# Who copies and who scales the attention's projections: from VectorE out of PSUM to ScalarE and GpSimd

## The chip, the cores and the metric

The kernel runs on one core of a Trainium2 chip. The metric is the device time of one execution in microseconds (us). A run of a kernel is one such time; medians of several runs are given, and one execution is profiled.

## What is computed

Input x is 16 sequences of 1024 tokens with 256 features. Three stages follow each other: half a mixture-of-experts layer, an attention, and another half layer of the same weights.

```python
x = x + 0.5 * ffn(layernorm(x))
x = x + attn(layernorm(x))
x = x + 0.5 * ffn(layernorm(x))
# attn:
q, k, v = x @ W_q, x @ W_k, x @ W_v
latent = (k + v) @ W_down_kv
k_rec, v_rec = latent @ W_up_k, latent @ W_up_v      # 16 heads of 16
scores = (q_h @ k_rec_h.T) / sqrt(256)
scores = scores * exp(-0.01 * abs(t_q - t_k))
out = softmax(scores) @ v_rec_h
return concat(out) @ W_o
# ffn: 8 experts, the top 2 of a router; silu(x @ gate) * (x @ up) @ down, weighted
```

The decay exp(-0.01 |t_q - t_k|) is a product of a factor of the query's time and one of the key's, in one of two signs according to which of the two is later. So each query and each key is stored twice: multiplied by a decay that falls with time and by one that rises. All sums are float32, the attention's scores are made of float32 numbers cut into three bfloat16 parts.

## The kernel before

The kernel is written for the five engines by hand. Each engine runs its own stream of instructions in order; semaphores tie them. `Attention` is the middle stage. `Attention.order` (L1344) yields one list of items, the plan, and the methods `sync`, `tensor`, `scalar`, `vector` and `gpsimd` each walk through the whole plan and issue what their engine has to do for an item. The place of an item in the plan is therefore its place in the queue of each engine that serves it.

The unit of the attention is a pair of heads, eight pairs for each of the 16 sequences (the code calls a sequence a batch, b), 128 pairs. A pair has eight steps. In a step TensorE makes four score tiles of 128x512 of the coming pair into a ring of four PSUM banks, from which VectorE takes maxima (`at_mx`, L2059; on the diagonal `at_Sd`, L2054), and four transposed score tiles of the current pair (L1757, and L1761 for the diagonal) into a ring of three banks, from which ScalarE takes exponentials into `at_P` (L1977). An item `W` then weighs the values with the exponentials of the step before (L1911). At the end of a pair VectorE makes `at_m` (L2068), and GpSimd subtracts it from the diagonal (`sub`, L2300), which needs that maximum.

Between the steps the plan strews the work for the coming batch. `unit_order` (L1470) has the projections: for each batch a `latent` item and eight of `project`, numbered 0 to 7, four of queries and four of keys (128 features by 512 tokens each). A projection goes as follows.

- `project`: TensorE multiplies (L1806 for queries, L1809 for keys, with two matmuls of `values` at L1815 beside it) into a bank of the score ring, and VectorE multiplies that bank twice, by each decay, into `qs` (L2159), and gives the bank back.
- `cast` 0: ScalarE casts `qs` to bfloat16 into `pt` (L1949). `rest` 0: GpSimd subtracts that part from `qs` (L2260; in batch 0 VectorE, L2031). `cast` 1 and `rest` 1 do so again for the second and third parts.
- `send`: SyncE writes the parts to DRAM, from where `stack` loads them head by head.

From batch 2 on an item stands in the next step wherever `unit_order` has a `None`: a cast 0 one step after its project, its rest one step later, and so on, six steps for a projection. In the first 48 steps, where batch 1 is made, the plan moves on twice a step: there project and cast 0 of one projection stand in the same step, the cast behind the project. Batch 0 is made ahead of the steps.

Beside that GpSimd gathers and adds the expert outputs for the next batch (`gather` L2221, two DMAs each; `add` L2229 and L2231; only up to batch 15), centres rows for the normalisation (`center` L2253) and for the router of the next layer (`r_center` L2281), and places rows for it (`r_place` L2293). In the plan of a steady batch the items that GpSimd serves ahead of project 4 are a gather, a `sub` and rest 1 of projection 3; ahead of project 5 `sub`, `r_center` and a gather; ahead of project 6 `r_place`, an `add` and rest 1 of projection 5; ahead of project 7 `r_place` and `r_center`. VectorE also works for the router; its instruction at L2116 adds a constant to two variances.

Two rings of signals carry the banks: `s_filled` and `s_read` for the score ring (index z, four banks), `filled` and `taken` for the ring of three (index a). `number` (L1534) counts the items of both.

Of the kernel before, what the change touches and what calls it, by code (L numbers as in the profile page):

```python
# [20 lines left out]
B = 16  # L21
# [1240 lines left out]
class Attention:  # L1262
# [4 lines left out]
    def __init__(self, nc, sig, x0, ys, tables, x1, x2, parts, mdram, xs, routes, cst, w, begin):  # L1267
# [12 lines left out]
        self.XR, self.xT, self.lat = sb("XR", [128, 8, D]), sb("xT", [128, 2, S]), sb("lat", [128, 512])  # L1280
        self.qs = sb("qs", [128, 2, 2, 512])
        self.pt = sb("pt", [128, 2, 3, 2, 512], BF16)
# [49 lines left out]
        self.filled, self.taken = sig.new("a_filled", len(self.unit)), sig.new("a_taken", len(self.unit))  # L1332
        self.s_filled, self.s_read = sig.new("a_s_filled", 34 * NPAIR + 20 * B), sig.new("a_s_read", 34 * NPAIR + 20 * B)
        self.shifted = sig.new("a_shifted", 2 * NPAIR)
# [199 lines left out]
    def number(self):  # L1534

        self.unit, self.s_unit, z = {}, {}, 0
        for item in self.plan:
            if item[0] in ("project", "mturn", "norm", "out", "r_logits", "r_rank"):
                self.s_unit[item] = z
                z += 1  # L1540
            if item[0] == "step" and item[1]:
                z += 4
                self.s_unit["scores", *item[1]] = z - 1
            if item[0] in ("weight", "turn", "latent", "values", "oturn", "r_turn"):
                self.unit[item] = len(self.unit)
            if item[0] == "step" and item[2]:
                p, kb = item[2]
                for hh in (1, 0):
                    for qh in range(2):
                        self.unit["T", p, kb, hh, qh] = len(self.unit)  # L1550
# [34 lines left out]
    def turned_read(self, b):  # L1585

        return self.s_full("project", b, 3 if b else 5)

# [146 lines left out]
    def tensor(self, e, w, ps, bank):  # L1735
# [28 lines left out]
        for item in self.plan:  # L1764
# [31 lines left out]
            if kind == "project":  # L1796
                b, i = at
                keys, hf, ch = self.projection(b, i)
                sl = slice(512 * ch, 512 * ch + 512)
                w.wait_ge(*self.s_read.at(z - 3))  # L1800
                of = bank[z % 4]
                z += 1
                if not keys:
# [3 lines left out]
                else:  # L1807
                    w.wait_ge(*self.result("latent", b))
                    ins = e.matmul(of, self.wuk[DL * ch:DL * ch + DL, 128 * hf:128 * hf + 128], self.lat[DL * ch:DL * ch + DL, :], start=True, stop=True)  # L1809
                    if b:  # L1810
# [6 lines left out]
                        last.then_inc(self.filled.sem, 1)  # L1817
                ins.then_inc(self.s_filled.sem, 1)
            if kind == "values":
# [96 lines left out]
    def scalar(self, e, w, ps, bank):  # L1916
# [3 lines left out]
        for item in self.plan:  # L1920
# [17 lines left out]
            if kind == "latent":  # L1938
                b = at[0]
                if b:  # L1940
                    w.wait_ge(*self.full("values", b - 1, self.last_values(b - 1)))
                    w.wait_ge(*self.s_full("project", b - 1, 7))
                e.activation(self.lat[:], of, ACT.Copy).then_inc(self.taken.sem, 1)
            if kind == "cast":
                b, i, c = at
                j = 8 * b + i
                w.wait_ge(*(self.part_lo.at(self.part_at(b, i, 0) + 1) if c else self.s_taken("project", b, i)))
                w.wait_ge(*self.parts_out[j % 2].at(96 * (j // 2)))
                e.activation(self.pt[:, j % 2, c], self.qs[:, i % 2], ACT.Copy).then_inc(self.part_hi.sem, 1)  # L1949
# [35 lines left out]
    def vector(self, e, w, ps, bank, own):  # L1985
# [7 lines left out]
        for kind, *at in self.plan:  # L1993
# [136 lines left out]
            if kind == "r_rank":  # L2130
# [14 lines left out]
                if (u + 1) % 2 == 0 and (u + 1) // 2 in self.routes.cuts:  # L2145
# [3 lines left out]
                    if part < self.routes.NH:  # L2149
                        w.wait_ge(*based)  # L2150
                        based = own.end(e.tensor_copy(base[:, 1 - u % 2], first[:, E * part:E * part + E]))
            if kind == "project":
                b, i = at
                of, ch = bank[z % 4], i % 2
                z += 1
                w.wait_ge(*self.s_filled.at(z))
                w.wait_ge(*self.part_lo.at(4 * (i // 2) if not b else max(16, 2 * (8 * b + i - 1))))
                for v in range(2):
                    ins = e.tensor_tensor(self.qs[:, i % 2, v], of, self.decay[:, v, 512 * ch:512 * ch + 512], ALU.mult)  # L2159
                ins.then_inc(self.s_read.sem, 1)  # L2160
            if kind == "norm":
# [16 lines left out]
            if kind == "out":  # L2178
                b, t2 = at
                u = 4 * b + t2  # L2180
                of = bank[z % 4]
                z += 1
                w.wait_ge(*self.s_filled.at(z))
                w.wait_ge(*self.res_in[t2 % 2].at(16 * (u // 2 + 1)))
                w.wait_ge(*self.res_out[t2 % 2].at(16 * (u // 2)))
                w.wait_ge(*self.r_normed.at(u - 1))
                e.tensor_tensor(self.ob[:, t2 % 2], of, self.res[:, t2 % 2], ALU.add).then_inc(self.s_read.sem, 1)

    def pick(self, e, w, own, b, t2):
# [16 lines left out]
    def gpsimd(self, e, w, own):  # L2206
# [3 lines left out]
        for kind, *at in self.plan:  # L2210
# [25 lines left out]
            if kind == "newton":  # L2236
# [10 lines left out]
                w.wait_ge(*k)  # L2247
                e.tensor_tensor(rs, rs, sq, ALU.mult).then_inc(self.spread.sem, 1)
            if kind == "center" and at[0]:
                b, t = at  # L2250
                w.wait_ge(*self.spread.at(b + 1))
                w.wait_ge(*self.x1_out.at(16 * (b + 1)))
                ins = e.tensor_scalar(self.XR[:, t, :], self.XR[:, t, :], self.mv[:, t, 0:1], self.rs[:, t:t + 1], ALU.subtract, ALU.mult)  # L2253
                if t == 7:
                    ins.then_inc(self.normed.sem, 1)
# [151 lines left out]
```

## Time and profile before

| | |
|---|---|
| median of 3 runs | 5622.2 us (5620.96 to 5628.72) |
| the profiled execution | 5626.25 us, its span 5624.4 us |
| mean granted TensorE clock | 0.968 |
| TensorE busy | 5218.0 us (93%) |
| VectorE busy | 4588.4 us (82%) |
| ScalarE busy | 3480.3 us (62%) |
| GpSimd busy | 2873.5 us (51%) |
| the chain of work that ended last | PE 75%, DVE 11%, POOL 8%, issue 3% |

In the profile PE is TensorE's matmuls and PEld its weight loads, DVE is VectorE, ACT ScalarE, POOL GpSimd, SP SyncE. A group of instructions is named by its line, engine and operation and by what it writes and reads (out<-in). Shares are means over three stages; the attention lies about between 900 and 4800 us of the span, and the part that concerns the change between 920 and 4490 us.

### The profile page before, as it was taken

The numbers are of one execution on the slowest core, as the hardware profiler recorded it, in microseconds if no ns is written. First come the engines' busy times: TensorE is split into PE (matmuls) and PEld (weight loads), VectorE is DVE, ScalarE is ACT, GpSimd is POOL, SyncE is SP. The second block draws the span as 40 slices with busy tenths as digits, with TensorE's granted clock in tenths as the row PEclk, the third lists the DMA queues.
The fourth block names the chain that finished last, engine by engine and source line by source line (L and its number), as shares of the span: only waits on it lengthen the run. The fifth ranks groups of instructions, "written<-read, shape, count | busy, mean of one in ns | idle before, by whom it ended". The sixth has DMA issues, their size and how long they took to land.

```text
span 5624.4 us, 113732 instructions
## 1 busy us (share of the span) xinstructions
PE 5218.0 (93%) x35034; PEld 3059.5 (54%) x35034; DVE 4588.4 (82%) x14324; ACT 3480.3 (62%) x7297; POOL 2873.5 (51%) x2938
## 2 busy tenths in 40 slices
PE   4999993889999999999999999999999999699997
PEld 3888882334444444444444444444444444588885
DVE  5886664778998989989899898998989897565876
ACT  4675552467667666676766766667666666455553
POOL 4673002456575665757657576575765523300555
PEclk9999996799999999999999999999999999899998
DMA  5664334445455555555555555555554443433887
GB/s 165 216 207 138 106 106 130 97 99 129 106 132 111 118 128 107 129 110 122 121 111 134 109 126 119 111 126 109 127 120 107 112 85 66 140 105 118 246 259 238
DMA packets 544717, 737.40 MB, mean 131 GB/s; under 512 B 80984, under 2 KB 460416, under 8 KB 544128
## 3 DMA queue, kind: packets, MB, share of 16 engines
q1 hardware_dynamic: 494976, 595.85, 44.0%
q0 software_dynamic: 49152, 134.28, 7.9%
q8 instruction: 298, 4.88, 0.4%
q14 instruction: 291, 2.38, 0.2%
HBM read 428.53 MB, written 301.33 MB: 130 GB/s over the span
## 4 chain that ended last, share of the span: by engine, by line
PE 75%; DVE 11%; POOL 8%; issue 3%; DMA 1%; ACT 1%; SPq 1%; POOLq 0%; DVEq 0%; ACTq 0%
PE psum L1911 14%; PE psum L1748 14%; PE psum L1757 11%; PE psum L989 7%; PE psum L402 6%; DVE at_mx L2059 4%; PE psum L1009 3%; PE psum L420 3%; PE psum L1761 3%; POOL at_xT L2221 2%; PE psum L1887 2%; PE psum L1806 2%; POOL at_Sd L2300 1%; DVE at_Sd L2054 1%; PE psum L978 1%
## 5 line engine op out<-in xcount | busy, mean ns | idle before, releaser
L1977 ACT ACTIVATE at_P<-psum 128x512 f32<-128x512 f32 x4096 | 2125.8, 602 | 996.9 <-PE psum L1757 530.7
L2059 DVE TENSOR_REDUCE at_mx<-psum 128x4 f32<-128x512 f32 x3584 | 2217.9, 681 | 184.6 <-PE psum L1748 179.2
L1748 PE MATMUL psum<-at_kst,at_qst 96*128 96x128 bf16 (+3 forms) x7168 | 1596.2, 293 | 74.8 <-DVE at_mx L2059 49.2
L1757 PE MATMUL psum<-at_qst,at_kst 99*128 99x512 bf16 (+3 forms) x5120 | 1461.4, 318 | 40.8 <-ACT at_P L1977 40.8
L1748 PEld LDWEIGHTS psum<-at_kst,at_qst 96*128 96x128 bf16 x7168 | 615.1, 98 | 1352.0 <-DVE at_mx L2059 577.3
L1911 PE MATMUL psum<-at_P,at_V 128*17 128x512 f32 x8192 | 1103.6, 611 | 0.0
L2300 POOL TENSOR_TENSOR at_Sd<-at_Sd,at_m 128x1024 f32<-128x1024 f32 x256 | 484.4, 1898 | 823.8 <-DVE at_m L2068 820.9
L1757 PEld LDWEIGHTS psum<-at_qst,at_kst 99*128 99x128 bf16 x5120 | 490.4, 98 | 177.8 <-ACT at_P L1977 65.7
L1761 PE MATMUL psum<-at_ident,at_Sd 128*128 128x128 f32 x2048 | 563.5, 275 | 0.0
L713 POOL DMA_INDIRECT m2Y<-ys,m2yi x256 | 245.6, 959 | 484.1 <-DVE m2X L636 411.0
L2054 DVE CUSTOM_DVE_ANT_0 at_Sd<-psum,at_Dm 128x128 f32<-128x128 f32 x2048 | 442.4, 287 | 60.4 <-PE psum L1748 60.0
L402 PE MATMUL psum<-m2wgu,m2xgT 128*128 x1728 | 450.7, 396 | 0.1
L989 PE MATMUL psum<-m1wgu,m1xgT 128*128 x1662 | 440.7, 401 | 4.5 <-issue 1.7
L2260 POOL TENSOR_TENSOR at_pt<-at_qs,at_pt 128x1024 bf16<-128x1024 f32 x120 | 256.1, 2135 | 224.1 <-ACT at_pt L1949 222.7
L1949 ACT ACTIVATE at_pt<-at_qs 128x1024 bf16<-128x1024 f32 x256 | 273.9, 1071 | 112.7 <-DMA parts<-at_pt 49.7
L402 PEld LDWEIGHTS psum<-m2wgu,m2xgT 128*128 128x128 f32 x1728 | 304.5, 188 | 68.0 <-issue 4.3
L2221 POOL DMA_INDIRECT at_xT<-ys,at_yib x248 | 244.4, 985 | 189.2 <-PE psum L1806 129.7
L989 PEld LDWEIGHTS psum<-m1wgu,m1xgT 128*128 128x128 f32 x1662 | 295.0, 190 | 66.7 <-issue 12.4
L2260 POOL TENSOR_TENSOR at_qs<-at_qs,at_pt 128x1024 f32<-128x1024 f32 x120 | 256.4, 2137 | 138.3 <-ACT at_pt L1949 136.7
L1761 PEld LDWEIGHTS psum<-at_ident,at_Sd 128*128 128x128 f32 x2048 | 289.4, 141 | 55.5
L1235 POOL DMA_INDIRECT xs<-m1X,m1idx x256 | 249.8, 976 | 134.3 <-issue 68.2
L453 ACT ACTIVATE m2X<-psum 128x256 f32<-128x256 f32 x288 | 110.8, 385 | 291.7 <-PE psum L402 289.4
(282 smaller groups left out, 7817.5 us busy)
## 6 DMA issues: line engine op xcount, KB each, us to landing
parts<-at_pt SPq DMA_DIRECT2D x768, 128.0 KB
at_qst<-parts SPq DMA_DIRECT2D x768, 128.0 KB
at_kst<-parts SPq DMA_DIRECT2D x128, 384.0 KB
m2X<-xs SPq DMA_DIRECT2D x288, 128.0 KB
ys<-m2X SPq DMA_DIRECT2D x288, 128.0 KB
m1xg<-xs SPq DMA_DIRECT2D x277, 128.0 KB
ys<-m1yb SPq DMA_DIRECT2D x277, 128.0 KB
at_kst<-parts SPq DMA_DIRECT2D x128, 256.0 KB
```

The source lines that it names most:

```text
L402: ins = e.matmul(gu, self.xgT[:, j % 3, p, 128 * (k // 3):128 * (k // 3) + 128], self.wgu[q][:, k // 3, bass.ds(expert[j] * 512, 512)], st ...
L989: ins = e.matmul(bank[2 + j % 2], self.xgT[:, j % 3, p, 128 * (k // 3):128 * (k // 3) + 128], self.wgu[q][:, k // 3, bass.ds(expert[j] * 5 ...
L1748: ins = e.matmul(bank[z % 4][:, col - 512 * u:col - 512 * u + ln], self.qst[0:96, s, side, 128 * t:128 * t + 128], self.kst[0:96, s, 1 - s ...
L1757: ins = e.matmul(turns[a % 3][:, q0 - 512 * qh:q0 - 512 * qh + ln], self.kst[0:99, s, side, 128 * kb:128 * kb + 128], self.qst[0:99, s, 1 ...
L1761: ins = e.transpose(turns[a % 3][:, 128 * (kb % 4):128 * (kb % 4) + 128], self.Sd[:, (2 * p + hh) % 4, kb, :], self.ident[:])
L1911: ins = e.matmul(V[c:c + 17, :], self.V[:, b % 2, kb, 2 * (p % 8) + hh, :], self.P[:, self.p_slot(p, kb, hh) % NP, 512 * qh:512 * qh + 512 ...
L1977: e.activation(self.P[:, i % NP, 512 * qh:512 * qh + 512], turns[a % 3], ACT.Exp).then_inc(self.taken.sem, 1)
L2054: ins = e.tensor_tensor_reduce(self.Sd[:, (2 * p + hh) % 4, 4 * u + t, :], of[:, t], self.Dm[:], 1.0, LOWEST, ALU.mult, ALU.max, accum_out ...
L2059: e.tensor_reduce(self.mx[:, p % 2, hh, 8 * o + 4 * u:8 * o + 4 * u + 4], of, op=ALU.max, axis=AX.X).then_inc(self.s_read.sem, 1)
L2221: e.indirect_dma_start(rows[:, 2 * t + k, :], None, self.ys, bass.IndirectOffsetOnAxis(ap=self.yib[:, 4 * half + t, k:k + 1], axis=0)).the ...
L2260: e.tensor_tensor(pt[:, j % 2, 2] if c else self.qs[:, i % 2], self.qs[:, i % 2], pt[:, j % 2, c], ALU.subtract).then_inc(self.part_lo.sem, 1)
L2300: e.tensor_tensor(sd, sd, self.m[:, p % 2, 8 * hh:8 * hh + 8].rearrange("p (t o) -> p t o", o=1).to_broadcast([128, 8, 128]), ALU.subtract ...
```

## The change

The projection goes to the ring of three banks instead of the score ring. ScalarE copies it from there to a new tile `qc` (two slots of 512 columns), in the place of the project item in its own order, and gives the bank back. The two multiplies by the decays read `qc` instead of PSUM; from batch 1 on GpSimd does them, at the place of the project item in its order, in batch 0 still VectorE. Cast 0 waits for them by a new signal, `scaled`. The copy of a projection waits until the one two before it is scaled, since it takes the same slot. What waited for the end of a project's matmuls waits for the other ring's signal now.

```diff
-        self.qs = sb("qs", [128, 2, 2, 512])
+        self.qs, self.qc = sb("qs", [128, 2, 2, 512]), sb("qc", [128, 2, 512])
...
-            if item[0] in ("project", "mturn", "norm", "out", "r_logits", "r_rank"):
+            if item[0] in ("mturn", "norm", "out", "r_logits", "r_rank"):
                 self.s_unit[item] = z
...
-            if item[0] in ("weight", "turn", "latent", "values", "oturn", "r_turn"):
+            if item[0] in ("weight", "turn", "latent", "project", "values", "oturn", "r_turn"):
                 self.unit[item] = len(self.unit)
...
@@ tensor @@
-                w.wait_ge(*self.s_read.at(z - 3))
-                of = bank[z % 4]
-                z += 1
+                of = to
...
-                ins.then_inc(self.s_filled.sem, 1)
+                ins.then_inc(self.filled.sem, 1)
...
@@ scalar @@
+            if kind == "project":
+                b, i = at
+                w.wait_ge(*self.scaled.at(8 * b + i - 1))
+                e.activation(self.qc[:, i % 2], of, ACT.Copy).then_inc(self.taken.sem, 1)
             if kind == "cast":
                 b, i, c = at
                 j = 8 * b + i
-                w.wait_ge(*(self.part_lo.at(self.part_at(b, i, 0) + 1) if c else self.s_taken("project", b, i)))
+                w.wait_ge(*(self.part_lo.at(self.part_at(b, i, 0) + 1) if c else self.scaled.at(j + 1)))
...
@@ vector @@
-            if kind == "project":
-                b, i = at
-                of, ch = bank[z % 4], i % 2
-                z += 1
-                w.wait_ge(*self.s_filled.at(z))
-                w.wait_ge(*self.part_lo.at(4 * (i // 2) if not b else max(16, 2 * (8 * b + i - 1))))
-                for v in range(2):
-                    ins = e.tensor_tensor(self.qs[:, i % 2, v], of, self.decay[:, v, 512 * ch:512 * ch + 512], ALU.mult)
-                ins.then_inc(self.s_read.sem, 1)
+            if kind == "project" and not at[0]:
+                self.scale(e, w, *at)
...
+    def scale(self, e, w, b, i):
+
+        w.wait_ge(*self.result("project", b, i))
+        w.wait_ge(*self.part_lo.at(4 * (i // 2) if not b else max(16, 2 * (8 * b + i - 1))))
+        for v in range(2):
+            ins = e.tensor_tensor(self.qs[:, i % 2, v], self.qc[:, i % 2], self.decay[:, v, 512 * (i % 2):512 * (i % 2) + 512], ALU.mult)
+        ins.then_inc(self.scaled.sem, 1)
...
@@ gpsimd @@
+            if kind == "project" and at[0]:
+                self.scale(e, w, *at)
```

## Rows read from the trace of the kernel before

**Rows 1.** Busy us per stretch: length, PE, PEld, DVE, ACT, POOL; then PEclk.

```profile
1110.00:1174.00 64.00, 47.61 (x285) 21.43 (x282) 42.27 (x103) 35.26 (x60) 56.74 (x36) 0.84 0.46 130
1728.40:1963.90 235.50, 228.29 (x1632) 111.54 (x1629) 212.52 (x654) 161.19 (x297) 147.69 (x146) 0.99 0.53 118
```

**Rows 2.** TensorE's waits, 1728.4 to 1963.9: total us, times, longest.

```profile
PE psum L1859 <- DVE at_mx L2059: 2.4, 1, 2.4
PE psum L1748 <- DVE at_mx L2059: 2.0, 2, 1.7
PE psum L1757 <- ACT at_P L1977: 1.6, 1, 1.6
PE psum L1835 <- DVE at_mx L2059: 1.0, 1, 1.0
```

**Rows 3.** Groups by line, 1100 to 4500: busy us, mean ns | idle before.

```profile
L2260 POOL TENSOR_TENSOR at_qs<-at_qs,at_pt 128x1024 f32<-128x1024 f32 x118 | 252.1, 2137 | 121.4 <-ACT at_pt L1949 119.7
...
L2159 DVE TENSOR_TENSOR at_qs<-psum,at_decay 128x512 f32<-128x512 f32 x234 | 150.1, 682 | 54.8 <-PE psum L1806 37.3 <-PE psum L1809 17.5
...
L1982 ACT ACTIVATE at_Ou<-psum 128x512 f32<-128x512 f32 x115 | 69.0, 600 | 82.2 <-PE psum L1911 82.2
```

**Rows 4.** Who waited for line L2159, whole span: us in all, times.

```profile
  PEld psum L1748: 3.4, 2
```

**Rows 5.** GpSimd's timeline in batch 4: start, us, instruction [idle before].

```profile
1814.07 2.15 POOL L2260 TENSOR_TENSOR at_pt<-at_qs,at_pt 128x1024 bf16<-128x1024 f32 x1
...
1824.65 2.36 POOL L2231 TENSOR_TENSOR at_XR<-at_XR,at_xT 128x1024 f32<-128x1024 f32 x1
...
1836.51 1.90 POOL L2300 TENSOR_TENSOR at_Sd<-at_Sd,at_m 128x1024 f32<-128x1024 f32 x1 [1.02 <-DVE at_m L2068]
...
1842.35 0.95 POOL L2221 DMA_INDIRECT at_xT<-ys,at_yib  x1 [0.31 <-issue]
...
1885.67 2.44 POOL L2281 TENSOR_SCALAR at_RX<-at_ob,at_rmv,at_rrs 128x256 f32<-128x256 f32 x2
```

**Rows 6.** ScalarE's timeline in batch 4.

```profile
1815.86 1.05 ACT L1949 ACTIVATE at_pt<-at_qs 128x1024 bf16<-128x1024 f32 x1
...
1837.72 2.06 ACT L1977 ACTIVATE at_P<-psum 128x512 f32<-128x512 f32 x4 [0.94 <-PE psum L1757]
1839.65 1.08 ACT L1949 ACTIVATE at_pt<-at_qs 128x1024 bf16<-128x1024 f32 x1
...
1852.30 1.06 ACT L1949 ACTIVATE at_pt<-at_qs 128x1024 bf16<-128x1024 f32 x1 [1.99 <-POOL at_qs L2260]
...
1889.46 1.08 ACT L1949 ACTIVATE at_pt<-at_qs 128x1024 bf16<-128x1024 f32 x1
```

**Rows 7.** VectorE's timeline in batch 4.

```profile
1824.84 2.20 DVE L2116 TENSOR_SCALAR at_rve<-at_rmv 128x2 f32<-128x2 f32 x1
```

**Rows 8.** Busy time and granted clock (PEclk) in short stretches, columns as in rows 1.

```profile
1824.90:1827.60 2.70, 1.10 (x9) 0.13 (x8) 2.70 (x3) 1.78 (x3) 2.60 (x2) 1.00 1.00 181
...
1829.40:1832.80 3.40, 3.40 (x16) 1.12 (x14) 3.07 (x8) 1.34 (x3) 2.85 (x7) 0.50 0.23 47
...
1852.30:1858.00 5.70, 4.14 (x29) 2.94 (x29) 3.57 (x28) 3.15 (x6) 4.44 (x6) 1.00 1.03 157
...
1153.50:1160.30 6.80, 4.65 (x16) 1.56 (x17) 1.85 (x3) 4.28 (x7) 6.64 (x4) 0.50 0.00 0
```

**Rows 9.** ScalarE's and GpSimd's timelines in batch 1.

```profile
1076.73 1.06 ACT L1949 ACTIVATE at_pt<-at_qs 128x1024 bf16<-128x1024 f32 x1 [2.35 <-DVE at_qs L2159]
...
1087.52 1.90 POOL L2300 TENSOR_TENSOR at_Sd<-at_Sd,at_m 128x1024 f32<-128x1024 f32 x1
...
1088.30 1.06 ACT L1949 ACTIVATE at_pt<-at_qs 128x1024 bf16<-128x1024 f32 x1 [2.51 <-DVE at_qs L2159]
```

**Rows 10.** GpSimd's and ScalarE's timelines in batch 15.

```profile
4426.28 2.43 POOL L2281 TENSOR_SCALAR at_RX<-at_ob,at_rmv,at_rrs 128x256 f32<-128x256 f32 x2
...
4427.21 1.08 ACT L1949 ACTIVATE at_pt<-at_qs 128x1024 bf16<-128x1024 f32 x1
```

More of the change, by code:

```diff
@@ L1332, in __init__ @@
         self.filled, self.taken = sig.new("a_filled", len(self.unit)), sig.new("a_taken", len(self.unit))
-        self.s_filled, self.s_read = sig.new("a_s_filled", 34 * NPAIR + 20 * B), sig.new("a_s_read", 34 * NPAIR + 20 * B)
+        self.s_filled, self.s_read = sig.new("a_s_filled", 34 * NPAIR + 12 * B), sig.new("a_s_read", 34 * NPAIR + 12 * B)
+        self.scaled = sig.new("a_scaled", 8 * B)
         self.shifted = sig.new("a_shifted", 2 * NPAIR)
@@ L1585, in turned_read @@
     def turned_read(self, b):
-        return self.s_full("project", b, 3 if b else 5)
+        return self.full("project", b, 3 if b else 5)
     def full(self, *item):
@@ L1941, in scalar @@
                     w.wait_ge(*self.full("values", b - 1, self.last_values(b - 1)))
-                    w.wait_ge(*self.s_full("project", b - 1, 7))
+                    w.wait_ge(*self.full("project", b - 1, 7))
                 e.activation(self.lat[:], of, ACT.Copy).then_inc(self.taken.sem, 1)
+            if kind == "project":
+                b, i = at
+                w.wait_ge(*self.scaled.at(8 * b + i - 1))
+                e.activation(self.qc[:, i % 2], of, ACT.Copy).then_inc(self.taken.sem, 1)
             if kind == "cast":
```

## The prediction

> **What bounds the kernel now.** I read one steady batch first, from the first decay multiply of batch 4 to that of batch 5, since batches 3 to 14 repeat it within a few tenths of a microsecond. It takes 235.5 us; TensorE is busy 228.3 of them, VectorE 212.5, ScalarE 161.2, GpSimd 147.7 [rows 1]. So TensorE sets the pace, and what a change is worth is what it does to TensorE's 7.2 us of idle time in a batch. The list of TensorE's waits says where those lie: 2.4, 2.0 and 1.0 us behind VectorE's reduces, 1.6 us behind ScalarE's exponentials [rows 2]. Each batch has eight projections, 0 to 3 of queries, 4 to 7 of keys.
>
> Next I asked who waits for the instructions that the change takes away. Two multiplies of 0.682 us stand at L2159 for each projection [rows 3]; over the whole run TensorE's weight loads at the scores waited for them 3.4 us in all, twice [rows 4]. VectorE is 90% busy, but its multiplies are not what TensorE waits for. What TensorE does wait for is seen in VectorE's row at 1824.84: a tensor_scalar on two elements took 2.20 us, until 1827.04 [rows 7]. GpSimd's add beside it ends at 1824.65 + 2.36 = 1827.01 [rows 5], so I read that the short instruction sat out GpSimd's long one; the reduces behind it came late, and the longest wait behind a reduce at the scores, 1.7 us [rows 2], is of that place.
>
> The Trainium skill (SBUF — State Buffer, "Who interferes with whom") states a rule for this: GpSimd shares one pair of SBUF ports with VectorE, and whichever of two contending instructions comes second is blocked for the whole of the first. The two ends above agree with it to 0.03 us. It speaks against a change that lengthens GpSimd's work, and stands as a rival below.
>
> **The clock.** A gap can cost more than itself. From 1824.9 to 1827.6 TensorE worked 1.10 of 2.7 us; the stretch 1829.4 to 1832.8 then ran at a granted clock of 0.50, which is 1.2 GHz, and 3.4 us of work there are worth 1.7. In batch 1, after a longer stall, TensorE worked 4.65 us of the stretch 1153.5 to 1160.3 at 0.50, a loss of 2.3. From 1852.3 to 1858.0 it was idle for 5.7 - 4.14 = 1.56 us, and the clock stayed at 1.00 [rows 8].
>
> **The change, part by part.**
>
> VectorE loses 240 multiplies (15 batches of 8 projections, two each), 240 x 0.682 = 164 us of busy time. On the path that is worth what waited for it, 0 to 3.4 us; I take 0.
>
> TensorE's matmuls stay; their result goes to the ring of three banks that the transposed scores use. A projection then waits until the second exponential of its own step is done, and the next step's third transposed score waits for the copy. I cost both at nothing: the cover is the projection's own matmuls and the weighted sum behind them. Where ScalarE is late the cover is gone, and that is counted below. The scores' ring gets a bank back for a while, worth nothing where VectorE isn't late.
>
> ScalarE gains 128 copies of 128x512 at 0.60 us [rows 3], 4.8 us in a batch in which it idles 74. A copy falls between the last exponential of a step and the first of the next, where ScalarE idles 0.94 us as at 1837.72 [rows 6]. Cost nothing.
>
> GpSimd gains two 128x512 multiplies per projection, of which the trace has no row. A 128x1024 tensor_tensor takes 1.90 us (the subtraction at 1836.51), 2.14 (L2260) or 2.36 (the add) [rows 3, 5]; halves pay their fixed part twice, so I take 2.3 us for the pair, between 1.9 and 2.5.
>
> The wait is what matters. In a steady batch the first cast of a projection stands on ScalarE one step later, ahead of all exponentials after it. It waited for VectorE, which was done in time; now it waits for GpSimd, which gets to the multiplies only after all that stands ahead of them in the plan, and from the fifth projection on GpSimd hardly pauses. One projection at a time, the end of GpSimd's multiplies against the time at which ScalarE began the cast:
> - Projections 0 to 3: GpSimd is free early enough, or up to 0.4 us late, which ScalarE's slack (below) takes: 0.
> - Projection 4: the subtraction ahead ends at 1814.07 + 2.15 = 1816.22 [rows 5], plus 2.3 is 1818.5; the cast began at 1815.86 [rows 6]: 2.65 us late.
> - Projection 5: ahead stand the shift of the diagonal at 1836.51, which waits for the pair's maximum and so can't run earlier, a centring, and a gather that ends at 1842.35 + 0.95 = 1843.30 [rows 5]. Plus 2.3 is 1845.6; the cast began at 1839.65 [rows 6]: 5.95 us late.
> - Projection 6: after the stall of 5 GpSimd has caught up and waits for the copy: 0.
> - Projection 7: 1885.67 + 2.44 + 2.3 = 1890.4 [rows 5] against 1889.46 [rows 6]: 0.95 us late.
>
> How much of a late cast reaches TensorE is in the trace: at 1852.30 ScalarE waited 1.99 us for GpSimd [rows 6], and TensorE then stood for 1.6 us [rows 2]. So the slack is 0.4 us, and TensorE loses 2.25, 5.55 and 0.55 us.
>
> To these come the clock and what is given back. Projection 5: 5.55, and 2.3 of half clock, less the 1.6 us at 1852.30, which go since GpSimd is then ahead: 6.2. Projection 4: 2.25, and 1.7 if the clock falls. If it does, TensorE is set back by more than GpSimd, the add that blocks VectorE until 1827.0 ends earlier against it, and the 1.7 us gap goes with its half clock (-3.4). That makes 0.5 to 2.3, or 3.9 if nothing is given back; I take 1.0. Projection 7: 0.4. Together 7.6 us a batch; the 13 batches 2 to 14 make 99.
>
> Batch 1 runs its units at double pace, so the cast stands in the same step as the projection. At 1076.73 [rows 9] it began right after VectorE's two multiplies (1.3 us); GpSimd needs a copy of 0.6 and 2.3 us, 1.6 more. That comes three times (projections 0, 2 and 7), 4.8. At projection 1 GpSimd is busy until 1087.52 + 1.90 = 1089.42, so the cast moves from 1088.30 [rows 9] to 1091.7: 3.4. At 3 to 6 GpSimd itself sets the pace, busy 56.7 of 64 us [rows 1]: four times 2.3, less a third of the 7.3 us that it idles (the rest lies between DMA issues), is 6.8. With 3 for the clock: 18. Batch 15 has no gathers; only projection 5 is late, 4426.28 + 2.43 + 2.3 = 4431.0 against 4427.21 [rows 10], 3.8: with slack and clock 5. Batch 0 keeps its multiplies on VectorE, behind a copy of 0.6: 1.
>
> Sum: 99 + 18 + 5 + 1 = 123 us. The profiled execution took 5626.25 us (its span is 5624.4), so 5749; the median of the runs is 4 us lower: **5745 us**.
>
> **The bounds.** Low: multiplies of 1.9 us, 1.7 us of clock at projection 5 and little at 4 and 7 make some 5 us a batch, with 15 for the other batches: 80 us, 5702. High: nothing given back at 4, 3.4 us of clock at 5 and a half clock at 7 make about 13 a batch, with 26: 195 us, 5817.
>
> **The rivals.**
> 1. Faster. VectorE's relief ends TensorE's gaps behind the reduces, 2.4 + 2.0 + 1.0 = 5.4 us a batch, and two stretches at half clock of 1.7 us each: 8.8 x 13 = 114 us, 5508. For it: VectorE's 90%. Against it: the gap at 1827 comes of a blocked instruction, and few waited for the multiplies. It decides if GpSimd's multiplies end before ScalarE reaches the casts at 1815.9 and 1839.7; by the rows they can't start before 1816.2 and 1843.3. Chance 0.06.
> 2. No difference: ScalarE and TensorE hide the stalls, 5622. The 1.99 us at 1852.30 were not hidden, so 0.04.
> 3. Short VectorE instructions alone pay, and the casts don't. GpSimd's longer work blocks more of them: 8 x 2.3 = 18.4 us more in 235.5 us is 8%, of some 12 such instructions a batch about one, at half of 2.3 us: 1.1 us a batch, 15 us in all, 5637; with part of the stalls on top, up to 5685. Against it: the queue ahead of projection 5. Chance 0.06. This is what the port rule of the Trainium skill (SBUF — State Buffer, "Who interferes with whom") makes of the change by itself.
> 4. Backlog. The stalls at 4, 5 and 7 each pull the clock down, what GpSimd does for the router and the next batch comes late as well, and the 15 us of rival 3 come on top: over 5830. Chance 0.04.
>
> **How the numbers follow.** The forecast has 0.80, within 5685 to 5830: the bounds, with 15 us of blocked instructions above them, and below them some 17 us for a GpSimd that gets further ahead after a stall than I reckon. A measurement of this kernel can tell about 0.2%, 11 us. Faster 0.06; same 0.04 from rival 2 and 0.01 from the low end of 3; slower 0.89.
>
> **What would show it.** In the changed trace the first casts should wait for GpSimd's multiplies about 2.6, 6 and 1 us at projections 4, 5 and 7, and the 2 us before the second cast of projection 5 should be gone. TensorE's wait behind the exponentials should rise from 1.6 to about 8 us a batch, VectorE's busy time fall by some 160 us without gain, GpSimd's rise by 120 x 2.3 = 276. A batch should take about 243 us. I'm wrong if the pair takes far less than 1.9 us, if the casts don't wait, or if TensorE's gaps behind VectorE go as well.

## The result: 2.45% slower

The changed kernel takes 5762.28 us (median of three, 5761.33 to 5765.26) against 5622.2: a ratio of 1.0245, with a 95% interval of 1.0227 to 1.0263. The prediction was 5745, within 5685 to 5830.

The busy times after show what was moved. VectorE (DVE) has lost 147 us, GpSimd (POOL) has gained 296, ScalarE (ACT) 74, and the span has grown by 139.1, to 5763.5.

```profile
PE 5283.4 (92%) x35034; PEld 3087.5 (54%) x35034; DVE 4441.3 (77%) x14084; ACT 3554.2 (62%) x7425; POOL 3169.4 (55%) x3178
```

Cut at the copy of each batch's latent, the span's growth lies as follows: batch 1 21.1 us (18 were predicted), batches 2 to 14 together 113.7 (99), from batch 15 on 7.6 (5), batch 0 with what is ahead of it -3.4 (1). The same batch 0 ends at 1067.3 us here and at 1069.2 and 1071.7 in two other runs below, so the last is nothing to explain.

The windows (columns as in [rows 1]) show batch 4 of after, then the stretch from the second cast of projection 3 to the first cast of projection 7, and three stretches in it at half clock. The last line is the first of these stretches, 3 to 7, in the kernel before.

```profile
1761.20:2005.50 244.30, 233.29 (x1632) 113.86 (x1630) 202.12 (x637) 165.99 (x306) 167.36 (x161) 0.97 0.51 114
1841.60:1935.70 94.10, 83.57 (x557) 42.70 (x554) 71.06 (x220) 58.29 (x106) 85.89 (x81) 0.91 0.48 122
1859.60:1863.00 3.40, 3.40 (x22) 2.81 (x22) 2.82 (x25) 1.73 (x3) 3.32 (x3) 0.50 1.05 201
1883.50:1890.30 6.80, 3.48 (x19) 1.17 (x20) 0.85 (x5) 3.00 (x5) 6.03 (x6) 0.50 0.62 192
1921.00:1927.80 6.80, 5.99 (x31) 2.41 (x35) 5.68 (x14) 1.89 (x4) 5.76 (x10) 0.50 0.20 61
```

```profile
1803.80:1889.50 85.70, 78.97 (x557) 40.24 (x554) 76.17 (x228) 55.90 (x103) 76.03 (x73) 0.96 0.53 135
```

The batch is 8.8 us longer (steady ones alternate between 243.7 and 244.3), and the stretch from projection 3 to 7 alone is 8.4 longer: nearly all of the cost lies there. TensorE's waits in batch 4, to be held against [rows 2]:

```profile
PE psum L1758 <- ACT at_P L1980: 7.5, 2, 5.6
PE psum L1858 <- DVE at_mx L2062: 2.4, 1, 2.4
PE psum L1834 <- DVE at_mx L2062: 0.4, 1, 0.4
PE psum L1749 <- DVE at_mx L2062: 0.4, 1, 0.4
```

The wait behind the exponentials has gone from 1.6 to 7.5 us; the 1.7 us gap behind VectorE is gone. ScalarE's timeline has the first casts of projections 4 and 5 and the second of 5 (line L1952, the wait in brackets), which answer to [rows 6]:

```profile
1856.55 1.06 ACT L1952 ACTIVATE at_pt<-at_qs 128x1024 bf16<-128x1024 f32 x1 [2.36 <-POOL at_qs L2190]
...
1885.22 1.06 ACT L1952 ACTIVATE at_pt<-at_qs 128x1024 bf16<-128x1024 f32 x1 [6.07 <-POOL at_qs L2190]
...
1896.86 1.08 ACT L1952 ACTIVATE at_pt<-at_qs 128x1024 bf16<-128x1024 f32 x1
```

The last waited 1.99 us before and waits no longer. GpSimd's timeline shows what the two late casts stood behind, line by line as reckoned: the rest of projection 3 ahead of the multiplies of projection 4, and shift, centring and gather ahead of those of 5. The pair takes 2.48 us.

```profile
1851.94 2.13 POOL L2266 TENSOR_TENSOR at_pt<-at_qs,at_pt 128x1024 bf16<-128x1024 f32 x1
1854.03 2.48 POOL L2190 TENSOR_TENSOR at_qs<-at_qc,at_decay 128x512 f32<-128x512 f32 x2
...
1875.90 1.90 POOL L2306 TENSOR_TENSOR at_Sd<-at_Sd,at_m 128x1024 f32<-128x1024 f32 x1
1877.78 2.43 POOL L2287 TENSOR_SCALAR at_RX<-at_ob,at_rmv,at_rrs 128x256 f32<-128x256 f32 x2
...
1881.73 0.94 POOL L2225 DMA_INDIRECT at_xT<-ys,at_yib  x1 [0.31 <-issue]
1882.70 2.48 POOL L2190 TENSOR_TENSOR at_qs<-at_qc,at_decay 128x512 f32<-128x512 f32 x2
```

One more loss stands in no list of waits. At a key projection TensorE's own timeline reads, before and after:

```profile
1859.69 0.69 PE L1809 MATMUL psum<-at_lat,at_wuk 64*128 64x512 f32 x1
1859.70 0.70 PE L1815 MATMUL psum<-at_wuv,at_lat 64*128 64x256 f32 x2
...
1860.76 1.05 PE L1911 MATMUL psum<-at_P,at_V 128*17 128x512 f32 x8
```

```profile
1904.65 0.69 PE L1808 MATMUL psum<-at_lat,at_wuk 64*128 64x512 f32 x1
1905.01 0.48 PE L1814 MATMUL psum<-at_wuv,at_lat 64*128 64x256 f32 x1
...
1906.07 1.05 PE L1910 MATMUL psum<-at_P,at_V 128*17 128x512 f32 x8
```

Before, the two matmuls of `values` started 0.01 us behind the projection's and ran beside them; 1.07 us later the weighted sum began. After, they start 0.36 us behind, and the weighted sum 1.42. The projection is now an item of the ring of three banks, so `values`, the next item, needs a bank that is freed one exponential later: in the trace the third of ScalarE's four exponentials from 1903.38 ends 0.05 us before 1905.01. In batches 2 to 14 it is so at all 52 key projections, four a batch: `values` starts 0.26 to 0.43 us behind, 0.01 before, and the weighted sum 0.37 us later in the mean. TensorE counts as busy all the while, since the projection runs, so it is no wait. The query projections lose a little too: their 104 matmuls in these batches (L1806 before, L1805 now) are 101.8 us of busy time in place of 97.8.

With that the account of batches 2 to 14 is:

| | before | after | adds |
|---|---|---|---|
| TensorE idle | 93.2 us | 154.9 us | 61.7 |
| TensorE busy at about half clock, of which half is lost | 81.9 us | 137.1 us | 27.6 |
| `values` late at 52 key projections, 0.37 us each | | | 19 |
| matmuls of 52 query projections | 97.8 us | 101.8 us | 4 |
| together, of 113.7 | | | 112 |

### The profile page after: what moved, and what is told of

Same layout as the page of the kernel before. It is cut to its first block, busy times and chain, and to the rows that moved or that the text cites. A ratio compares the mean times of both kernels' runs of the same rounds, so it can differ in the third digit from the quotient of the medians.

```text
span 5763.5 us, 113848 instructions
## 1 busy us (share of the span) xinstructions
PE 5283.4 (92%) x35034; PEld 3087.5 (54%) x35034; DVE 4441.3 (77%) x14084; ACT 3554.2 (62%) x7425; POOL 3169.4 (55%) x3178
## 4 chain that ended last, share of the span: by engine, by line
PE 72%; POOL 11%; DVE 10%; issue 4%; DMA 1%; ACT 1%; SPq 1%; POOLq 0%; DVEq 0%; ACTq 0%
PE psum L1910 13%; PE psum L1749 13%; PE psum L1758 10%; PE psum L989 7%; PE psum L402 7%; PE psum L1009 3%; PE psum L420 3%; DVE at_mx L2062 3%; PE psum L1762 3%; POOL at_xT L2225 3%; PE psum L1805 2%; POOL at_qs L2190 2%; PE psum L1886 1%; DVE at_Sd L2057 1%; POOL at_RX L2287 1%
## 5 line engine op out<-in xcount | busy, mean ns | idle before, releaser
L1758 PE MATMUL psum<-at_qst,at_kst 99*128 99x512 bf16 (+3 forms) x5120 | 1476.3, 321 | 135.7 <-ACT at_P L1980 135.6
L2190 POOL TENSOR_TENSOR at_qs<-at_qc,at_decay 128x512 f32<-128x512 f32 x240 | 300.3, 1272 | 192.7 <-ACT at_qc L1946 192.3
L1952 ACT ACTIVATE at_pt<-at_qs 128x1024 bf16<-128x1024 f32 x256 | 273.4, 1069 | 201.6 <-POOL at_qs L2190 155.3
```

What stands on the lines that cost most here:

```text
L1758: ins = e.matmul(turns[a % 3][:, q0 - 512 * qh:q0 - 512 * qh + ln], self.kst[0:99, s, side, 128 * kb:128 * kb + 128], self.qst[0:99, s, 1 ...
L2190: ins = e.tensor_tensor(self.qs[:, i % 2, v], self.qc[:, i % 2], self.decay[:, v, 512 * (i % 2):512 * (i % 2) + 512], ALU.mult)
```

## The experiments

Ratios are against the kernel before, run beside each (5627.49 to 5628.7 us). In the expectations Q is the theory of the prediction: GpSimd's queue ahead of the multiplies makes casts late, and the places in the queue decide. Its wide form says that GpSimd has no time left between projections 3 and 7, so that any work added to it there costs. P is the port theory: VectorE's short instructions, blocked by GpSimd's, carry the cost. R says that the copies and the ring of three cost it, V that VectorE's relief is worth something by itself.

**VectorE relieved of work.** Two runs ask what VectorE's relief is worth. The first is the kernel before with one of VectorE's two multiplies left out.

```diff
-                for v in range(2):
+                for v in range(1 if b else 2):
                     ins = e.tensor_tensor(self.qs[:, i % 2, v], of, self.decay[:, v, 512 * ch:512 * ch + 512], ALU.mult)
```

> The kernel before with one of VectorE's two multiplies per projection left out from batch 1 on (the part for the rising decay keeps batch 0's values); nothing is moved anywhere. It measures VectorE's relief by itself. Theory Q: TensorE does not wait for the multiplies, so 5610 to 5630 us, the small gain being batch 1, where the first cast stands right behind them (8 x 0.68 = 5 us). Theory V: 120 x 0.68 = 82 us less, 5540 to 5570.

5629.47 us, 1.0001 (0.9992 to 1.001), as Q has it; batch 1 gained 1.6 us where 5 were expected. The second makes the change for projections 0 to 3 of batches 2 to 15 alone; the others stay as before.

```diff
...
+    def scaled_by_vector(self, b, i):
+        return b < 2 or i >= 4
...
-            if kind == "project" and at[0]:
+            if kind == "project" and not self.scaled_by_vector(*at):
                 self.scale(e, w, *at)
```

> Part of the change alone: copies by ScalarE and multiplies by GpSimd for projections 0 to 3 of batches 2 to 15 (56 of 120), where GpSimd's queue is short; all others stay as before the change, VectorE out of the score ring. Theory Q (late casts behind GpSimd's queue, and GpSimd's longer work blocking VectorE's short instructions, are the whole cost; VectorE's relief is worth nothing): no cast waits for more than 0.4 us, 5615 to 5635 us, the kernel before within 0.3%. Theory V (VectorE's relief is worth something by itself, hidden by the stalls): 56 x 1.36 = 76 us less VectorE work, so 5550 to 5600. Theory R (copies and the ring of three cost it): 5622 + 56/120 of 140 = 5687.

5628.34 us, 0.9998 (0.9989 to 1.0007). Together the two say that half of VectorE's relief gains nothing, and that at projections 0 to 3 the change as a whole costs nothing.

**The other half.** The change for projections 4 to 7 of batches 2 to 15 alone; the cut is against the edit above.

```diff
-        return b < 2 or i >= 4
+        return b < 2 or i < 4
```

> The other half of the change alone: ScalarE's copies and GpSimd's multiplies for projections 4 to 7 of batches 2 to 15 (56 of 120); batches 0 and 1 and projections 0 to 3 as before the change. Theory L (from the fifth projection to the last GpSimd is busy without a pause in the kernel before already, and what it gets on top lengthens that stretch, in whatever order it stands): the whole cost of the change in the steady batches, 243 to 244.5 us a batch, 5725 to 5745 us, where the half with projections 0 to 3 cost nothing. If the eight projections share the cost: 5680.

5746.77 us, 1.021 (1.0193 to 1.0227), 2 us above the range of L, with batches of 243.7 to 244.4 us, as in the full change, and its batch 1 unchanged. So projections 4 to 7 carry the whole cost of a steady batch. The two halves give GpSimd the same number of multiplies, so it is not their number that costs, as P would have it, but the stretch that they fall in. `values` is late at all 52 key projections here as well (0.36 to 0.43 us), and at none in the run above. The wait of ScalarE and the stretch from 3 to 7:

```profile
ACT at_pt L1970 <- POOL at_qs L2215: 9.0, 3, 6.1
```

```profile
1823.80:1918.40 94.60, 84.00 (x561) 42.61 (x557) 71.02 (x228) 58.18 (x106) 85.82 (x81) 0.93 0.51 126
```

**The multiplies without the rest.** The kernel before, with two multiplies of the same size added to GpSimd at each projection's place. Their result goes to a tile that nobody reads, so no cast waits for them, and copies and rings are as before.

```diff
...
+            if kind == "project" and at[0]:
+                b, i = at
+                w.wait_ge(*self.loaded.at(272))
+                w.wait_ge(*self.s_full("project", b, i))
+                for v in range(2):
+                    e.tensor_tensor(self.qd[:, v], self.decay[:, 0, 0:512], self.decay[:, v, 512 * (i % 2):512 * (i % 2) + 512], ALU.mult)
```

> The kernel before, with VectorE's multiplies out of PSUM left as they are, and on GpSimd beside them two 128x512 multiplies per projection from batch 1 on, at the place of the projection in its order and after its matmuls, into a tile that nobody reads. Theory Q in its narrow form (only the first cast's wait costs): 5622 to 5635. Theory Q in its wide form (whatever stands in GpSimd's queue behind the multiplies is late too): the first casts don't wait, the second cast of projection 5, which waited 1.99 us, waits about 6, batch 1 gains some 8 us, and the time is 5690 to 5715. Theory R: 5622. Theory P: 5637, with no cast later than before.

5718.14 us, 1.016 (1.0143 to 1.0177), 3 us above the range of Q's wide form; batches 2 to 14 take 6.6 us more than before in the mean, batch 4 takes 242.4. So the work itself costs, with nobody waiting for its result. The stall shows elsewhere: in batch 4 the second cast of projection 5 waits 8.6 us (about 6 expected) for its rest, which GpSimd does behind the idle multiplies.

```profile
ACT at_pt L1949 <- POOL at_qs L2266: 8.6, 1, 8.6
```

What the full change has beyond that, 2.1 us a batch in the mean, is about what the late `values` (4 x 0.37 = 1.5) and the query projections (0.3) come to. With the ring as before, `values` starts 0.01 us behind the projection at all 52 here.

**Half the multiplies.** The changed kernel with one of GpSimd's two left out.

```diff
-        for v in range(2):
+        for v in range(1 if b else 2):
```

> The changed kernel with one of GpSimd's two multiplies per projection left out from batch 1 on (the part for the rising decay keeps batch 0's values). The measured multiply is 1.27 us. Theory Q: the casts at projections 4 and 5 wait 1.27 us less, 1.1 and 4.8 us in place of 2.4 and 6.1; a steady batch takes about 241 us in place of 244, batch 1 some 10 us less than with both; 5705 to 5725 us. Theory R: 5762, unchanged. Theory P: half of what the change costs, 5690.

5702.39 us, 1.0132 (1.0115 to 1.0148), batches of 239.1 to 240.7, a little less than Q had. The casts wait 1.2 and 4.4 us in place of 2.4 and 6.1. Half the work leaves about half the cost.

**The multiplies earlier in GpSimd's queue.** The changed kernel, in which GpSimd alone walks a reordered plan: from batch 2 on the multiplies of projections 4, 5 and 7 stand ahead of `sub`, rest, `r_center` and gather.

```diff
-        for kind, *at in self.plan:
+        for kind, *at in self.sooner():
```

> The changed kernel with GpSimd's own order changed at three projections of each batch from 2 on: at projection 5 it does the multiplies ahead of the diagonal's shift, the centring and the gather of that step, at projection 4 ahead of a shift and the subtraction that end the step before, at projection 7 ahead of the centring. The same instructions, all engines else unchanged. Theory Q: the waits of 2.4, 6.1 and 0.7 us go, a steady batch takes 235 to 238 us, only batch 1's 21 us stay, and the time is 5630 to 5660 us. Theory R and theory P: GpSimd's work and the ring are the same, 5745 to 5765.

5707.87 us, 1.0143 (1.0126 to 1.016). This missed: place was to have mattered most, and only two fifths of the cost went. The long waits are gone, but four short ones take their place (0.9 to 1.7 us, first and second casts of projections 5 and 6), and VectorE's maximum of a pair, now beside other work of GpSimd, takes 907 ns in the mean, 388 in the kernel before. TensorE waits 1.4 us behind the exponentials in batch 4, but 7.4 behind the reduces (2.9, 2.8 and 1.7). The maxima:

```profile
L2091 DVE TENSOR_TENSOR at_m<-at_mab 128x16 f32<-128x16 f32 x112 | 101.6, 907 | 4.1 <-DVE at_mab L2086 0.3
```

**VectorE multiplies the copy.** The changed kernel with the multiplies left to VectorE; only copy and rings are new.

```diff
-            if kind == "project" and not at[0]:
+            if kind == "project":
                 self.scale(e, w, *at)
...
-            if kind == "project" and at[0]:
-                self.scale(e, w, *at)
```

> The changed kernel with one part undone: ScalarE copies every projection from the ring of three as in the change, but VectorE does the multiplies by both decays, from the copy, in all batches; GpSimd does none. Theory Q (the casts wait behind GpSimd's queue): the casts at projections 4, 5 and 7 no longer wait 2.4, 6.1 and 0.7 us, a steady batch goes from 244 us back to 235 to 237, batch 1 loses its 21 us but for the copies (8 x 0.6 = 5), and the time is 5615 to 5645 us. Theory R (the copies and the ring of three cost it): still 5740 to 5765. Theory P (ports: longer GpSimd work blocks VectorE's short instructions): GpSimd's work is as before the change, so 5622, but the multiplies now read two SBUF tensors and some of them should take 1 to 2.5 us in place of 0.68.

5720.43 us, 1.0167 (1.015 to 1.0184). The time misses all three theories, but what P said of the multiplies came. The same multiplies of 128x512, 0.682 us each from PSUM [rows 3], take 1.092 in the mean, up to 2.62, when both operands lie in SBUF. It takes both, SBUF and GpSimd: of the 256 multiplies in SBUF, the 128 beside which GpSimd computes nothing take 0.69 us in the mean and at most 0.74, the 128 beside its work 1.44; before, from PSUM, none takes more than 0.69 beside that work. The group by line, then one pair in VectorE's timeline and the two subtractions of GpSimd beside it:

```profile
L2190 DVE TENSOR_TENSOR at_qs<-at_qc,at_decay 128x512 f32<-128x512 f32 x230 | 242.1, 1092 | 111.7 <-ACT at_qc L1946 110.3
```

```profile
1766.87 3.69 DVE L2190 TENSOR_TENSOR at_qs<-at_qc,at_decay 128x512 f32<-128x512 f32 x2 [1.13 <-ACT at_qc L1946]
...
1765.82 4.20 POOL L2304 TENSOR_TENSOR at_Sd<-at_Sd,at_m 128x1024 f32<-128x1024 f32 x2 [3.94 <-DVE at_m L2071]
```

Two subtractions of 1.90 us each took 4.20 here (the first 1.90, the second 2.34), so both engines lost. The Trainium skill (SBUF — State Buffer, "Who interferes with whom") says that a VectorE instruction with two SBUF inputs contends with a GpSimd instruction that reads SBUF, and one with a single SBUF input doesn't, outside the modes that use both port pairs. The 1.44, 0.69 and 0.69 us agree.

The run also shows what GpSimd's multiplies did. Without them no cast of batch 4 waits more than 1.2 us for GpSimd, TensorE waits 0.7 us behind the exponentials, and the stretch from 3 to 7 takes 85.3 us (86.7 in the mean of batches 3 to 14), 85.7 before. The batch still takes 240.2 us: the ring's cost is there, and TensorE waits 9.0 us behind VectorE's reduces, 5.4 before.

**The blocked instructions taken away.** The Trainium skill (SBUF — State Buffer, "Who interferes with whom") says that a tensor_reduce on trn2 never contends. In the run below all 128 took 185 to 191 ns, where the tensor_tensor in their place took up to 2.05 us, which agrees. So the kernel before was given a maximum of a pair as a reduction over one tile, and the constant that L2116 adds to the variances is added by GpSimd; with it goes VectorE's wait for the variances.

```diff
-                e.tensor_tensor(self.m[:, p % 2, :], self.mab[:, 0, :], self.mab[:, 1, :], ALU.max).then_inc(self.m_max.sem, 1)
+                e.tensor_reduce(self.m[:, p % 2, :], self.mab[:].rearrange("p a t -> p t a"), op=ALU.max, axis=AX.X).then_inc(self.m_max.sem, 1)
...
-                    k = own.end(e.bn_aggr(self.rmv[:, t, :], self.rst[:, t, :]))
-                w.wait_ge(*k)
-                e.tensor_scalar_add(self.rve[:], self.rmv[:, :, 1], EPS).then_inc(self.r_var.sem, 1)
+                    k = e.bn_aggr(self.rmv[:, t, :], self.rst[:, t, :])
+                k.then_inc(self.r_var.sem, 1)
...
+                k = own.end(e.tensor_scalar(ve, self.rmv[:, :, 1], EPS, None, ALU.add))
+                w.wait_ge(*k)
```

> The kernel before with the two VectorE instructions that stretch beside GpSimd replaced, the same numbers computed: the constant is added to the router's variances by GpSimd itself, just before the power, and the pair's maximum is a reduce over one tile in place of a tensor_tensor of two halves of it. If the stretched instructions (61 and 128 of them, 44 and 25 us above their shortest) are what makes TensorE wait behind VectorE's reduces, as the prediction read it, the gaps of 1.7, 1.0 and most of 2.4 us in a batch go with two stretches at half clock: 13 x (3 to 8) us, 5515 to 5585. If they only coincide with the gaps, 5615 to 5625.

5582.38 us, 0.9917 (0.9903 to 0.993): faster than both kernels. A steady batch takes about 232 us. The maximum takes 187 ns, TensorE's waits behind the reduces shrink from 5.4 us to 0.6, and the add of the constant is cheap on GpSimd:

```profile
L2068 DVE TENSOR_REDUCE at_m<-at_mab 128x16 f32<-128x32 f32 x117 | 21.9, 187 | 4.0
...
L2265 POOL TENSOR_SCALAR at_rve<-at_rmv 128x2 f32<-128x2 f32 x56 | 12.9, 231 | 56.2 <-DVE at_rmv L2114 52.5
```

```profile
PE psum L1757 <- ACT at_P L1977: 4.4, 1, 4.4
PE psum L1859 <- DVE at_mx L2059: 0.6, 1, 0.6
```

But the wait behind the exponentials grew from 1.6 to 4.4: the second cast of projection 5 now waits 4.9 us for GpSimd, 1.99 before. Part of the gain came back as a wait for GpSimd.

**The same on the changed kernel**, with its own order and with the multiplies earlier (the two edits above together).

> The changed kernel with the same two instructions replaced. The casts still wait 2.4, 6.1 and 0.7 us behind GpSimd's queue in a steady batch. If late casts and blocked instructions are separate costs, this gains what the same edit gains in the kernel before, or less where the stalls already hide it: 5670 to 5730 us. If the blocked instructions were the main cost of the change (theory P), it comes down to that kernel, within 20 us.

> The changed kernel with GpSimd's multiplies moved ahead at projections 4, 5 and 7 (as in the run that did only that) and the two stretched VectorE instructions replaced as well. That run kept 240.5 us a steady batch, and its trace shows the pair's maximum at 0.91 us in the mean where it takes 0.17 alone. Theory Q+P (late casts and blocked VectorE instructions are the two costs, and the second took over when the first was cut): a steady batch falls to 231 to 236 us, batch 1 keeps its 19, 5595 to 5650 us. Theory Q alone in its wide form (GpSimd's load as such, wherever it stands in the queue): other casts become late, a batch stays at 239 to 242, 5690 to 5715.

5787.22 us, 1.0287 (1.0272 to 1.0303), and 5725.54, 1.0171 (1.0154 to 1.0188). Both missed: what gains 0.8% on the kernel before costs about 0.4% on the changed one, and 0.3% with the multiplies earlier (there the two intervals just overlap). In the first the casts of 4, 5 and 7 wait 2.7, 6.9 and 5.0 us (2.4, 6.1 and at most 0.8 in the change). My reading is that VectorE's pauses had given GpSimd time to catch up; that is argued, not shown.

**The rest earlier too.** To remove the 4.9 us that were left in the version without blocked instructions, GpSimd does rest 0 of projection 5 (in batch 1 those of 3 to 6) right behind the project item; then also with the change at projections 0 to 3.

```diff
...
+        for b, i in [(1, i) for i in range(3, 7)] + [(b, 5) for b in range(2, B)]:
+            item = plan.pop(plan.index(("rest", b, i, 0)))
+            plan.insert(plan.index(("project", b, i)) + 1, item)
```

> The kernel before with the two stretched VectorE instructions replaced, and GpSimd's order changed so that the first subtraction of projection 5 (and of projections 3 to 6 of batch 1) follows the projection's place instead of the gathers and the shift behind it. Without that order this kernel's second cast of projection 5 waited 4.9 us and TensorE 4.5, with a stretch of 6.8 us at half clock. Theory Q (what stands ahead in GpSimd's queue sets TensorE's stall): that wait goes, 4.5 and about 2.5 us a batch, and part of batch 1's stalls: 5470 to 5510 us. If GpSimd's load as such sets the pace there, another wait takes its place: 5560 to 5585.

> The same kernel with the change's copies and GpSimd multiplies for projections 0 to 3 of batches 2 to 15 only. VectorE is relieved of 76 us in a kernel in which TensorE no longer waits behind blocked VectorE instructions. Theory Q+P (VectorE's relief is worth nothing while TensorE sets the pace): the same time as without, within 0.3%. Theory V: up to 70 us less.

5622.12 us, 0.9991 (0.9981 to 1.0001), and 5629.75, 1.0005 (0.9995 to 1.0015). The first missed both of its ranges: the wait didn't go, it went on to the second cast of projection 6 and grew.

```profile
ACT at_pt L1957 <- POOL at_qs L2267: 8.6, 1, 8.6
```

The second came out as expected: VectorE's relief, with the work that it gives GpSimd at projections 0 to 3, brings nothing here either.

**All runs in one view.** The stretch from the second cast of projection 3 to the first of 7, in batch 4:

| kernel | stretch, us | GpSimd busy in it, us | difference |
|---|---|---|---|
| before | 85.7 | 76.0 | 9.7 |
| one of VectorE's multiplies left out | 85.7 | 76.0 | 9.7 |
| change at 0 to 3 only | 87.0 | 76.1 | 10.9 |
| idle multiplies added | 92.5 | 84.1 | 8.4 |
| half the multiplies | 90.2 | 81.2 | 9.0 |
| multiplies earlier | 90.5 | 83.5 | 7.0 |
| VectorE multiplies the copy | 85.3 | 77.9 | 7.4 |
| change at 4 to 7 only | 94.6 | 85.8 | 8.8 |
| the change | 94.1 | 85.9 | 8.2 |
| without blocked instructions | 82.4 | 73.3 | 9.1 |
| the same, rest earlier | 85.4 | 74.3 | 11.1 |
| that and the change at 0 to 3 | 86.4 | 74.6 | 11.8 |
| the change, without blocked instructions | 95.4 | 86.6 | 8.8 |
| that, multiplies earlier | 91.5 | 84.2 | 7.3 |

The length follows GpSimd's busy time: what is left over stays within 7.0 and 11.8 us. (The 87.0 of the change at 0 to 3 is high for its kernel; batches 3 to 14 have 85.1 in the mean.) Before the change GpSimd waits for another engine in this stretch only once, 1.0 us for a maximum; its other waits are the pauses of 0.3 us between its own DMA issues. GpSimd is full there, though over the run it is busy 51%.

## Why the prediction was right, and where it was off

- **Direction and mechanism: right.** Casts wait for GpSimd's multiplies at projections 4 and 5 by 2.36 and 6.07 us (2.65 and 5.95 predicted), and TensorE waits 7.5 us behind the exponentials (about 8). At projection 7 the wait is 0 to 0.8 (0.95). The 1.99 us before the second cast of 5 are gone. The either-or at projection 4 occurs in both forms: batch 4 has the half clock at 1859.6 and not the gap behind VectorE, batch 9 the gap of 1.68 us and no half clock there, and so on in turn from batch 3 to 14.
- **VectorE's relief: right at 0**, by the two runs that relieve it and gain nothing. Rival 1 falls.
- **The multiplies: a little too cheap.** The pair was taken as 2.3 us and takes 2.48, within 1.9 to 2.5; GpSimd gained 296 us, not 276. VectorE lost 147, not 164: the two multiplies of a pair overlap in time, so that 234 of them are 150.1 us of busy time in [rows 3] and not 160.
- **The step that failed: "I cost both at nothing"**, of the projection in the ring of three banks. The cover named was the projection's own matmuls and the weighted sum behind them, but what waits is not the projection: it is `values` behind it, which ran beside those matmuls and now starts 0.37 us late, with nothing beside the projection meanwhile. Four a batch make 1.5 us, 19 us in batches 2 to 14, more than the whole 14.7 by which these batches were underestimated; the query projections add 4. R is right to that extent: some 23 of the 113.7 us. It is shown by the runs: `values` is late wherever the key projections went to the ring of three, and nowhere else.
- **Clock and idle time: near, and some luck in the sum.** Of the predicted 7.6 us a batch 2.3 were clock and 5.3 idle time and the like; measured are 27.6 / 13 = 2.1 and 61.7 / 13 = 4.7. So these terms were about 9.5 us too high in batches 2 to 14 and hid part of what the ring was short of.
- **"TensorE sets the pace" was only true of the batch as a whole.** Between projections 3 and 7 GpSimd sets it too. The prediction priced each cast by its place in GpSimd's queue; that gave the right waits for this order, but the runs with another order show that moving an item only moves the stall. The chain of waits of the kernel before shows it when it is taken for this stretch alone: for 25 us, from 1827.12 to 1852.3, it runs on GpSimd and its pauses without work of another engine.

```profile
1824.84 2.21 DVE at_rve L2116
1827.12 0.74 POOL at_rrs L2266
...
1836.51 1.90 POOL at_Sd L2300
...
1849.16 0.94 POOL at_xT L2221
1850.11 2.17 POOL at_qs L2260
1852.32 0.94 issue
1853.26 0.59 ACT at_P L1977
```

- **Ports.** Rival 3 made them 15 us. In the change they stayed aside: between 1100 and 4500 us the short add took 960 ns in the mean before and 909 after, the maximum of a pair 388 and 341. Taking the blocked instructions out gained 0.8% on the kernel before, and TensorE's waits behind the reduces went from 5.4 to 0.6 us a batch, as the prediction's reading of the 2.20 us row [rows 7] has it. With GpSimd's rest earlier the gain was gone again, so it depends on what GpSimd does next.

Open are why the kernel without blocked instructions and with the change is slower than the change alone, why the rest earlier made things worse, and about 1 of the 113.7 us.

## What to carry to other kernels

Before work is moved to an engine that is half idle over the run, take the stretch in which it must do that work, and follow the chain of waits there: an engine without a pause in it has no room, and a better place in its queue gave back only two fifths of the cost here. Where an item changes to another ring, look for who comes next in that ring, and whether something that ran side by side still does; a loss of that kind leaves the engine busy and stands in no list of waits. A wait that is removed ahead of a full engine goes to the next instruction that depends on it, so take work off that engine first.

## What the runs showed of the hardware

- A 128x512 multiply on VectorE takes 0.68 us with one operand in PSUM, beside GpSimd's work or not. With both in SBUF it takes 0.69 us alone and 1.44 in the mean beside that work, and slows GpSimd in turn: two subtractions of 1.90 us took 4.20.
- The same wait of TensorE, 2.4 us behind a reduce between projections 6 and 7, was followed by 3.4 us at a granted clock of 0.52 in batch 4 before and went with 6.8 us at 0.50 in batch 4 after. In the changed kernel batches 4, 6 and 8 have 6.8 us at half clock there, 3, 5 and 7 have 3.4. What a stall costs in clock differs within one run, so such a term needs a range.
- GpSimd takes 1.27 us for a 128x512 multiply of float32 and 1.90 for a 128x1024 subtraction.
